# Two routed blocks of the last attention step become the first of fifteen pairs

## The chip, the cores and the metric

The kernel runs on one core of one Trainium2 chip. The metric is the device time of one execution in microseconds (us), lower is better; a kernel's time is the median of its runs. Engines are called by their short names: PE (TensorE, matrix products), DVE (VectorE), ACT (ScalarE), POOL (GpSimd), SP (SyncE, which only starts transfers here).

## What is computed

The input x has 2 batches of 2048 rows of 256 numbers. Two residual blocks follow each other, each with a layer norm ahead of it:

```
x1 = x  + LN(attn(norm(x)))     # q, k, v: two-layer MLPs with gelu; scores masked causally, no softmax
x2 = x1 + ffn(norm(x1))         # row s of a batch goes through one of 8 tiles:
                                #   idx = argmax(pe @ sign(tile_sigs).T);  y = W[idx] @ row + b[idx]
```

The tile of a row depends on its position alone, so it is the same for both batches.

## The kernel before, in words

**Attention in eight steps.** A step takes 512 rows (four chunks of 128); each batch has four steps. While the outputs of step s are made, the q, k and v of step s+1 are made too. The causal sum over earlier chunks is kept as a running state, so each chunk's output is a product with that state plus products with the masked scores of its own step. The last step (`LAST`, number 7) has no step behind it: its four chunk outputs (`last_out(0)` to `last_out(3)`) stand alone at the end of the attention. Every float32 product is made from three reduced ones: each operand is split into a rounded part (made by ACT, a CAST) and the rest (made by DVE), and PE multiplies high by high, high by low and low by high.

**Routing.** A finished row of x1 is normalized only later, so x1 rows are written with their scale and shift into a table in DRAM, sorted by tile. POOL does that with a scatter per chunk (`rows_sorted`, DMA_INDIRECT `sorted_rows<-xres,slot_i`). The table is then read back in blocks of 128 rows, each of one tile: 37 blocks ("slots"), numbered 0 to 36. SP loads them in order (`slot_rows<-sorted_rows`). Blocks 21 to 36 can hold rows of the last step, so SP waits for its two scatters (`EARLY`) before it loads block 21. The last two chunks of the last step (`DENSE`) are not sorted: they go through all eight tiles at the very end, with a mask, and SP writes their results (`dense`, `out_dram<-xres`).

**A block's way.** ACT normalizes it (`slot_norm`), PE transposes it, ACT and DVE split it, PE multiplies it by its tile's weights, DVE adds the product to the x1 rows (`slot_out` for one block, `pair_out` for two), and POOL scatters the finished rows to their places in the output (`slots`, DMA_INDIRECT `out_dram<-h` or `out_dram<-slot_rows`, L1688). Blocks below `AMID` go one at a time, interleaved by hand into the last two attention steps; blocks from `AMID` on go in pairs behind the last output, through several PSUM banks taken in turn. There is one semaphore count for finished work, `y_done`: one for each single block, one for each pair.

**Order.** Each engine's program is written out by hand and every engine runs its own in order; semaphores tie them together. POOL's program in the last step:

```
for n in ns:                                             # slots(ns), L1684
    pool.wait_ge(y_done, n + 1 if n < AMID else AMID + (n - AMID) // 2 + 1)
    pool.indirect_dma_start(out=out_rows, ...            # L1688
...
slots((4, 5, 6))
rstd_out(LAST, (0, 1))     # scale of outputs 0 and 1, waits for DVE's statistics of them
slots((7,))
rstd_x1(LAST, (0, 1))      # scale and shift of x1 rows, waits for DVE's x1_var(LAST, (0, 1))
rstd_out(LAST, (2, 3))
rows_sorted(LAST, (0, 1))  # the two scatters that block 21 waits for
slots((8,))
rstd_x1(LAST, (2, 3))
slots(range(9, SLOTS))     # the other 28 blocks
```

DVE's program there goes `scores_rest(LAST)` (the rest of the masked scores, without which `last_out(0)` can't start), `out_centred(LAST, c)` for each output c, `x1_final`, `x1_stats`, `x1_var` for chunks 0 and 1 and then 2 and 3, with `slot_out` and `slot_rest` of blocks 6 to 8, and from `pair_rest(0)` on the pairs' work, between them. A power on POOL (`rs<-ve,half`, `xres<-ve,half`) is how `rstd_out` and `rstd_x1` take a root.

Of the kernel before, what the change touches and what calls it, by code (L numbers as in the profile page):

```python
# [40 lines left out]
LAST = STEPS - 1  # L41
# [12 lines left out]
FIRST = (STEPS - 2) * CH - NT + 1  # L54
EARLY = (STEPS - 1) * CH - NT + 1

AHEAD, AMID = 6, 9
CLASSES = PER
NOWHERE = 2 * NB * T
FILLS = 16  # L60
# [12 lines left out]
def mk_seq_kernel(nc, x, w1, w2, bias_cols, rows3, sigs2, ffn_w, ffn_b, pe, out):  # L73
# [5 lines left out]
    with ExitStack() as ctx:  # L79
# [221 lines left out]
        def t_bank(n):  # L301
            return sc_ps if n < AHEAD else ring[1]
# [155 lines left out]
        def _(te):  # L458
# [224 lines left out]
            def slot_transposes(n):  # L683
                te.wait_ge(xnb_done, n + 1)
                if n == 0:
                    te.wait_ge(ones_set, 1)
                    te.wait_ge(sc_lo, LAST)
                elif n == AHEAD:
                    te.wait_ge(v_sum, 2 * STEPS)
                else:  # L690
                    te.wait_ge(xb_lo, n)
                for k in range(KC):
                    last = te.transpose(t_bank(n)[:, cols(k)], xn[:, n % CH, cols(k)], ident[:, :])
                last.then_inc(xb_t, 1)

            def slot_products(n):
                te.wait_ge(xb_lo, n + 1)
                if n == 0:
                    te.wait_ge(wf_lo, NT)
                else:  # L700
                    te.wait_ge(y_done, n)
                mm3(w_ps[:, 0:C], [[xb_all[:, n % XB, a, cols(k)] for a in range(2)] for k in range(KC)],
                    [[wf[:, a, k, bass.ds(tiles[n], C)] for a in range(2)] for k in range(KC)]).then_inc(y_ps, 1)
# [92 lines left out]
            last_state(0)  # L796
            last_state(1)
            slot_products(6)
            slot_transposes(7)
            last_out(0)  # L800
            last_out(1)
            last_state(2)
            slot_products(7)
            slot_transposes(8)
            last_out(2)
            last_state(3)
            slot_products(8)
            last_out(3)
            pair_transposes(0)
            pair_transposes(1)  # L810
# [9 lines left out]
        def _(act):  # L820
# [39 lines left out]
            def scores_rounded(s):  # L860
                if s < LAST:
                    act.wait_ge(sc_mask, s + 1)
                else:
                    act.wait_ge(diagonal, CH - 1)
                full = sc32 if s == LAST else sc_ps
                nc.scalar.copy(scT[:, 0, :], full[:, :]).then_inc(sc_hi, 1)
# [70 lines left out]
            def slot_norm(n):  # L937
                if n < SLOTS:
                    act.wait_ge(slot_in[n % LOADS], 16 * (n // LOADS) + 16)
                else:  # L940
                    act.wait_ge(shift3, STEPS + 1)
                if n >= AMID + CH:
                    act.wait_ge(xb_t, AMID + (n - CH - AMID) // 2 + 1)
                elif n >= CH:
                    act.wait_ge(xb_t, n - CH + 1)
                else:
                    act.wait_ge(fill, FILLS * LAST + 2)
                r = row_buf(n) if n < SLOTS else dense_rows(n - SLOTS)
                nc.scalar.activation(xn[:, n % CH, 0:C - 1], r[:, 0:C - 1], ACT.Identity, bias=r[:, SHIFT:SHIFT + 1],
                                     scale=r[:, RSTD:RSTD + 1]).then_inc(xnb_done, 1)  # L950
# [15 lines left out]
            def slot_rounded(n):  # L966
                act.wait_ge(xb_t, n + 1)
                if n == 0:
                    act.wait_ge(res_done, STEPS)
                if n >= XB:  # L970
                    act.wait_ge(y_ps, n - XB + 1)
                nc.scalar.copy(xb_all[:, n % XB, 0, :], t_bank(n)[:, 0:C]).then_inc(xb_hi, 1)

            def last_rounded(j):

                act.wait_ge(diagonal, j + 1)
                w = (CH - 1 - j) * P
                nc.scalar.copy(sc_off[:, 0, off_at[j]:off_at[j] + w], sc_bank[j][:, P:P + w]).then_inc(off_hi, 1)
# [78 lines left out]
            last_rounded(1)  # L1057
            slot_norm(8)
            last_rounded(2)
            slot_norm(9)  # L1060
            scores_rounded(LAST)
            slot_rounded(7)
            slot_norm(10)
            slot_norm(11)
            slot_rounded(8)
            slot_norm(12)
            for m in range(PAIRS + 1):
                pair_rounded(m)
                if m + 2 <= PAIRS:
# [3 lines left out]
        def _(dve):  # L1073
# [309 lines left out]
            def slot_rest(n):  # L1383
                dve.wait_ge(xb_hi, n + 1)
                nc.vector.tensor_tensor(xb_all[:, n % XB, 1, :], t_bank(n)[:, 0:C],
                                        xb_all[:, n % XB, 0, :].bitcast(F32), ALU.subtract).then_inc(xb_lo, 1)
# [153 lines left out]
            last_rest(2)  # L1540
            scores_rest(LAST)
            slot_out(6)
            slot_rest(7)
            out_centred(LAST, 0)
            out_centred(LAST, 1)
            slot_out(7)
            slot_rest(8)
            x1_final(LAST, (0, 1))
            out_centred(LAST, 2)
            x1_stats(LAST, (0, 1))  # L1550
            slot_out(8)
            x1_var(LAST, (0, 1))
            out_centred(LAST, 3)
            pair_rest(0)
# [17 lines left out]
        def _(pool):  # L1572
# [150 lines left out]

            slots((4, 5, 6))
            rstd_out(LAST, (0, 1))
            slots((7,))
            rstd_x1(LAST, (0, 1))
            rstd_out(LAST, (2, 3))
            rows_sorted(LAST, (0, 1))
            slots((8,))  # L1730
            rstd_x1(LAST, (2, 3))
            slots(range(9, SLOTS))

# [52 lines left out]
```

## Time and profile before

| | |
|---|---|
| median of 3 runs | 310.15 us (309.99 to 311.32) |
| the profiled execution | 309.99 us, of which the profile's span is 308.1 us |
| busy share of the span | PE 94%, PEld 84%, DVE 75%, ACT 64%, POOL 53% |
| granted TensorE clock | 0.987 of full speed over the span |

The span runs from the core's first instruction to its last; 1.9 us of the profiled execution lie around it. A busy share is an average over a long attention part, in which PE is nearly always busy, and the last 50 us, in which the engines' parts are different.

### The profile page before, as it was taken

Reading aid. Unit: us, or ns where it says so; the run is one execution under the profiler, and the core shown is the slowest. Engines: PE = TensorE matmul, PEld = TensorE weight load, DVE = VectorE, ACT = ScalarE, POOL = GpSimd, SP = SyncE. Lnnn points to the kernel's source line nnn. Section 1 sums busy time; section 2 is a strip of 40 time slices with the busy share of each in tenths; the row PEclk is TensorE's granted clock in tenths of the full one; section 3 lists DMA queues with packets and bytes.
Section 4 is the critical chain, followed back from the end, with each engine's and each line's share of the span. In section 5 each row is a group of like instructions: output and inputs, shape, how many; then the busy total and the mean of one; then the engine's idle time right before and its main releaser. Section 6 shows DMA issues by size and latency. Waiting matters only on the chain.

```text
span 308.1 us, 5597 instructions
## 1 busy us (share of the span) xinstructions
PE 289.1 (94%) x1874; PEld 258.8 (84%) x1874; DVE 231.5 (75%) x515; ACT 198.3 (64%) x391; POOL 162.9 (53%) x229
## 2 busy tenths in 40 slices
PE   6899999999999999999989999999999998889990
PEld 6778988898789989888978898889898898889970
DVE  4698779789978966986697579758956888767661
ACT  2388567767586778578667866886877554598000
POOL 3710622180469174937544653557364575777771
PEclk9899999999999999999999999999999999999997
DMA  7818960002010311111021100016021251393220
GB/s 200 285 44 255 342 188 34 0 2 68 34 55 17 99 41 37 49 54 37 35 102 38 54 17 0 2 70 181 11 88 37 84 185 60 107 321 136 78 68 18
DMA packets 24193, 27.20 MB, mean 88 GB/s; under 512 B 4643, under 2 KB 22052, under 8 KB 24102
## 3 DMA queue, kind: packets, MB, share of 16 engines
q1 hardware_dynamic: 15750, 13.06, 14.4%
q0 software_dynamic: 3296, 8.46, 7.9%
q10 hardware_dynamic: 5120, 5.33, 5.4%
q8 instruction: 16, 0.26, 0.4%
q14 instruction: 11, 0.09, 0.1%
HBM read 13.72 MB, written 14.03 MB: 90 GB/s over the span
## 4 chain that ended last, share of the span: by engine, by line
PE 61%; DVE 15%; issue 6%; DMA 5%; POOL 5%; ACT 3%; SPq 1%; POOLq 0%; ACTq 0%; DVEq 0%
PE ring L463 36%; PE o_ps L463 8%; PE sc_ps L463 6%; PE s_ps L463 5%; POOL out_dram L1688 4%; DMA w_stage<-w1v 3%; PE ring L557 2%; DVE xres L1179 2%; PE ring L476 2%; DMA sorted_rows<-xres,slot_i 2%; DMA slot_rows<-sorted_rows 1%; DVE xnT L1098 1%; DVE st L1186 1%; PE w_ps L600 1%; PE w_ps L463 1%
## 5 line engine op out<-in xcount | busy, mean ns | idle before, releaser
L463 PE MATMUL ring<-xnT,w_sp 128*128 128x512 f32 x288 | 75.0, 405 | 2.3 <-issue 1.2
L463 PEld LDWEIGHTS ring<-xnT,w_sp 128*128 128x128 f32 x288 | 52.8, 192 | 15.1 <-DVE hT L1103 1.9
L836 ACT ACTIVATE ring<-ring,b_cols 128x512 f32<-128x512 f32 x48 | 31.7, 660 | 24.5 <-PE ring L463 23.3
L463 PE MATMUL ring<-hT,w_sp 128*128 128x512 f32 x192 | 46.4, 396 | 0.0
L1103 DVE TENSOR_TENSOR hT<-ring,hT 128x512 fp32r<-128x512 f32 x48 | 32.6, 684 | 14.1 <-ACT hT L839 13.8
L463 PEld LDWEIGHTS ring<-hT,w_sp 128*128 128x128 f32 x192 | 35.3, 188 | 8.2 <-DVE hT L1103 0.2
L1643 POOL DMA_INDIRECT sorted_rows<-xres,slot_i x30 | 30.7, 1022 | 8.4 <-issue 6.6
L1609 POOL TENSOR_TENSOR vtok<-v,vtok 128x512 fp32r<-128x512 f32 x14 | 17.6, 1278 | 30.7 <-ACT vtok L858 30.6
L1590 POOL TENSOR_SCALAR nm<-mv 128x4 f32<-128x4 f32 x8 | 1.8, 229 | 58.0 <-DVE mv L1085 58.0
L839 ACT CAST hT<-ring 128x512 fp32r<-128x512 f32 x48 | 28.2, 587 | 1.5
L463 PE MATMUL o_ps<-state,qT 128*128 128x256 f32 x174 | 26.5, 289 | 0.0
L1688 POOL DMA_INDIRECT out_dram<-slot_rows x23 | 22.5, 980 | 7.0 <-issue 6.4
L463 PE MATMUL s_ps<-vtok,ktok 128*128 128x256 f32 x168 | 24.9, 284 | 0.0
L463 PEld LDWEIGHTS ring<-w_sp,hT 128*128 128x128 f32 x192 | 23.9, 189 | 0.6
L463 PE MATMUL ring<-w_sp,hT 128*128 128x256 f32 x192 | 24.4, 284 | 0.0
L463 PEld LDWEIGHTS o_ps<-state,qT 128*128 128x128 f32 x174 | 23.3, 189 | 1.3 <-issue 0.3
L1179 DVE SCALAR_TENSOR_TENSOR xres<-cen,rs,xres 128x256 f32<-128x256 f32 x32 | 21.8, 694 | 0.3 <-issue 0.3
L463 PEld LDWEIGHTS s_ps<-vtok,ktok 128*128 128x128 f32 x168 | 22.1, 191 | 0.0
L463 PE MATMUL sc_ps<-qT,kT 128*128 128x128 f32 (+1 forms) x174 | 21.6, 280 | 0.0
L1109 DVE SCALAR_TENSOR_TENSOR qT<-ring,b_cols,qT 128x512 fp32r<-128x512 f32 x16 | 12.0, 750 | 12.3 <-ACT qT L845 12.3
L463 PEld LDWEIGHTS sc_ps<-qT,kT 128*128 128x128 f32 x174 | 20.4, 192 | 0.2
L1151 DVE TENSOR_TENSOR state<-s_ps,state 128x512 fp32r<-128x512 f32 x27 | 18.3, 677 | 2.4 <-ACT state L878 2.4
(211 smaller groups left out, 611.6 us busy)
## 6 DMA issues: line engine op xcount, KB each, us to landing
sorted_rows<-blank ACTq DMA_DIRECT2D x1, 4810.0 KB, 18.2
xt<-x SPq DMA_DIRECT2D x8, 512.0 KB, 3.6
slot_rows<-sorted_rows SPq DMA_DIRECT2D x23, 130.0 KB, 3.1
w_stage<-tile_w SPq DMA_DIRECT2D x8, 256.0 KB, 2.8
h<-sorted_rows SPq DMA_DIRECT2D x14, 130.0 KB, 3.9
hT<-position_table POOLq DMA_DIRECT2D x1, 512.0 KB, 6.7
sorted_rows<-xres,slot_i POOLq DMA_INDIRECT x30, 2.7
row_stage<-rows ACTq DMA_DIRECT2D x1, 384.0 KB, 7.9
```

Of the source, the lines that this page charges most:

```text
L463: last = te.matmul(o, lhs[k][a], rhs[k][c], start=start and k == 0 and i == 0, stop=stop and k == n - 1 and i == 2, skip_group_check=check)
L476: last = te.transpose(ring[k][:, cols(c)], xn[:, c, cols(k)], ident[:, :])
L557: last = te.transpose(ring[(14 + n) % 3][:, cols(i)], k32[:, i % 2, cols(2 * n + i // 2)], ident[:, :])
L836: nc.scalar.activation(full, ring[(2 + m) % 3][:, :], ACT.Gelu, bias=b1c[:, m // 2, m % 2:m % 2 + 1]).then_inc(gelu, 1)
L839: nc.scalar.copy(hT[:, m, 0, :], full).then_inc(h_hi, 1)
L1103: nc.vector.tensor_tensor(hT[:, m, 1, :], ring[(2 + m) % 3][:, :], hT[:, m, 0, :].bitcast(F32), ALU.subtract).then_inc(h_lo_dve, 1)
L1109: nc.vector.scalar_tensor_tensor(out=qT[:, 1, j, :], in0=ring[(8 + j) % 3][:, :], scalar=b2c[:, Q, j:j + 1], in1=qT[:, 0, j, :].bitcast(F3 ...
L1151: nc.vector.tensor_tensor(state[:, 1, :], s_ps[:, :], state[:, 0, :].bitcast(F32), ALU.subtract).then_inc(s_lo, 1)
L1179: nc.vector.scalar_tensor_tensor(out=xres[s % XR][:, c, 0:C], in0=cen[:, c, :], scalar=rs2[:, c:c + 1], in1=xres[s % XR][:, c, 0:C], op0=A ...
L1609: nc.gpsimd.tensor_tensor(vtok[:, 1, 2 * j:2 * j + 2, :], v32[:, 2 * j:2 * j + 2, :], vtok[:, 0, 2 * j:2 * j + 2, :].bitcast(F32), ALU.sub ...
L1643: pool.indirect_dma_start(out=sorted_rows, out_offset=bass.IndirectOffsetOnAxis(ap=at, axis=0), in_=xres[s % XR][:, c, :], in_offset=None) ...
L1688: pool.indirect_dma_start(out=out_rows, out_offset=bass.IndirectOffsetOnAxis(ap=row_buf(n)[:, PLACE:PLACE + 1].bitcast(I32), axis=0), in_= ...
```

## The change

The constant `AMID` goes from 9 to 7. Blocks 7 and 8 are no longer single blocks inside the last step; they are the first pair, and there are 15 pairs where there were 14. In PE's program the outputs follow each other with block 6's product alone among them. On DVE `slot_out` and `slot_rest` of blocks 7 and 8 are gone from between the outputs and the x1 steps, and on ACT the rounding of the scores (`scores_rounded`) moves ahead of a normalization. On POOL the scatters of blocks 7 and 8 both stand behind the last two `rows_sorted`.

```diff
-AHEAD, AMID = 6, 9
+AHEAD, AMID = 6, 7
@@ PE @@
             slot_products(6)
-            slot_transposes(7)
             last_out(0)
             last_out(1)
             last_state(2)
-            slot_products(7)
-            slot_transposes(8)
             last_out(2)
             last_state(3)
-            slot_products(8)
             last_out(3)
@@ ACT @@
             slot_norm(8)
             last_rounded(2)
+            scores_rounded(LAST)
             slot_norm(9)
-            scores_rounded(LAST)
-            slot_rounded(7)
             slot_norm(10)
-            slot_norm(11)
-            slot_rounded(8)
-            slot_norm(12)
@@ DVE @@
             slot_out(6)
-            slot_rest(7)
             out_centred(LAST, 0)
             out_centred(LAST, 1)
-            slot_out(7)
-            slot_rest(8)
             x1_final(LAST, (0, 1))
             out_centred(LAST, 2)
             x1_stats(LAST, (0, 1))
-            slot_out(8)
             x1_var(LAST, (0, 1))
             out_centred(LAST, 3)
@@ POOL @@
             slots((4, 5, 6))
             rstd_out(LAST, (0, 1))
-            slots((7,))
             rstd_x1(LAST, (0, 1))
             rstd_out(LAST, (2, 3))
             rows_sorted(LAST, (0, 1))
-            slots((8,))
+            slots((7, 8))
             rstd_x1(LAST, (2, 3))
             slots(range(9, SLOTS))
```

Line numbers of the changed program are up to 12 lower. The order of instructions on POOL from block 4's scatter on, before (`xres1` are the x1 rows of the last step, `out_0_dram` is the output, `h32` holds blocks 0 to 10):

```order
L1688 DMA out_0_dram<-h32 4096x256 [waits y_done] x3
L1621 TENSOR_TENSOR ve2<-mv2,eps 128x2 [waits o_aggr]
L1623 TENSOR_TENSOR rs2<-ve2,half 128x2 [waits var2]
L1688 DMA out_0_dram<-h32 4096x256 [waits y_done]
L1632 TENSOR_TENSOR xres1<-ve3,half 128x2 [waits var3]
L1635 TENSOR_TENSOR xres1<-nm3,xres1 128x2 [waits rstd3]
L1621 TENSOR_TENSOR ve2<-mv2,eps 128x2 [waits o_aggr]
L1623 TENSOR_TENSOR rs2<-ve2,half 128x2 [waits var2]
L1643 DMA sorted_rows<-xres1,slot_i 4736x260 [waits shift3]
L1643 DMA sorted_rows<-xres1,slot_i 4736x260
L1688 DMA out_0_dram<-h32 4096x256 [waits y_done]
```

The same place on POOL in the changed program:

```order
L1676 DMA out_0_dram<-h32 4096x256 [waits y_done] x3
L1609 TENSOR_TENSOR ve2<-mv2,eps 128x2 [waits o_aggr]
L1611 TENSOR_TENSOR rs2<-ve2,half 128x2 [waits var2]
L1620 TENSOR_TENSOR xres1<-ve3,half 128x2 [waits var3]
L1623 TENSOR_TENSOR xres1<-nm3,xres1 128x2 [waits rstd3]
L1609 TENSOR_TENSOR ve2<-mv2,eps 128x2 [waits o_aggr]
L1611 TENSOR_TENSOR rs2<-ve2,half 128x2 [waits var2]
L1631 DMA sorted_rows<-xres1,slot_i 4736x260 [waits shift3]
L1631 DMA sorted_rows<-xres1,slot_i 4736x260
L1676 DMA out_0_dram<-h32 4096x256 [waits y_done] x2
```

Block 7's output scatter has moved from between the two roots to a place behind the two `sorted_rows` scatters, next to block 8's; both now wait for the first pair's `y_done`.

On ACT, around the rounding of the last step's scores (`scT<-sc32`), before:

```order
L978 CAST ktok<-ring2 128x256 [waits diagonal]
L949 ACTIVATE xn<-h32 128x255 [waits xb_t,slot_in0]
L978 CAST ktok<-ring0 128x128 [waits diagonal]
L949 ACTIVATE xn<-h32 128x255 [waits xb_t,slot_in1]
L866 CAST scT<-sc32 128x512 [waits diagonal]
L972 CAST xb<-ring1 128x256 [waits y_ps,xb_t]
L949 ACTIVATE xn<-h32 128x255 [waits xb_t,slot_in2]
```

And in the changed program:

```order
L974 CAST ktok<-ring2 128x256 [waits diagonal]
L945 ACTIVATE xn<-h32 128x255 [waits xb_t,slot_in0]
L974 CAST ktok<-ring0 128x128 [waits diagonal]
L862 CAST scT<-sc32 128x512 [waits diagonal]
L945 ACTIVATE xn<-h32 128x255 [waits xb_t,slot_in1]
L945 ACTIVATE xn<-h32 128x255 [waits xb_t,slot_in2]
L960 CAST xnT<-ring0 128x512 [waits fill,xb_t]
```

The rounding of the scores has moved ahead of one normalization, and the rounding of block 7 alone (`xb<-ring1`) is gone: blocks 7 and 8 are rounded together in the last row.

On DVE, from the second output's centring to the statistics of the x1 rows, before:

```order
L1169 SCALAR_TENSOR_TENSOR cen<-o_ps1,mv2,row_stage 128x256 [waits o_aggr]
L1391 TENSOR_TENSOR h32<-w_ps,h32 128x256 [waits y_ps]
L1385 TENSOR_TENSOR xb<-ring1,xb 128x256 [waits xb_hi]
L1179 SCALAR_TENSOR_TENSOR xres1<-cen,rs2,xres1 128x256 [waits res_done,rstd2,o_cen]
L1179 SCALAR_TENSOR_TENSOR xres1<-cen,rs2,xres1 128x256
L1164 BN_STATS st2<-s_ps 128x6 [waits o_ready]
L1167 BN_AGGR mv2<-st2 128x2 [waits o_stat]
L1169 SCALAR_TENSOR_TENSOR cen<-s_ps,mv2,row_stage 128x256 [waits o_aggr]
L1186 BN_STATS st3<-xres1 128x6 [waits x1_made]
L1186 BN_STATS st3<-xres1 128x6
L1391 TENSOR_TENSOR h32<-w_ps,h32 128x256 [waits y_ps]
L1197 BN_AGGR mv3<-st3 128x2 [waits stat3,shift3]
```

And in the changed program:

```order
L1161 SCALAR_TENSOR_TENSOR cen<-o_ps1,mv2,row_stage 128x256 [waits o_aggr]
L1171 SCALAR_TENSOR_TENSOR xres1<-cen,rs2,xres1 128x256 [waits res_done,rstd2,o_cen]
L1171 SCALAR_TENSOR_TENSOR xres1<-cen,rs2,xres1 128x256
L1156 BN_STATS st2<-s_ps 128x6 [waits o_ready]
L1159 BN_AGGR mv2<-st2 128x2 [waits o_stat]
L1161 SCALAR_TENSOR_TENSOR cen<-s_ps,mv2,row_stage 128x256 [waits o_aggr]
L1178 BN_STATS st3<-xres1 128x6 [waits x1_made]
L1178 BN_STATS st3<-xres1 128x6
L1189 BN_AGGR mv3<-st3 128x2 [waits stat3,shift3]
```

The additions of blocks 7 and 8 (`h32<-w_ps,h32`) and the split of block 8 (`xb<-ring1,xb`) have left this stretch; nothing else in it has moved.

## Rows read from the trace of the kernel before

**Rows 1.** The page: busy us, share of the span and instructions of each engine

```profile
PE 289.1 (94%) x1874; PEld 258.8 (84%) x1874; DVE 231.5 (75%) x515; ACT 198.3 (64%) x391; POOL 162.9 (53%) x229
```

**Rows 2.** Timeline, end of the span: start, length, engine, line, tiles [idle before]

```profile
301.22 0.98 POOL L1688 DMA_INDIRECT out_dram<-h  x1 [0.30 <-issue]
301.52 0.34 SPq L451 DMA_DIRECT2D out_dram<-xres  x1
```

**Rows 3.** Waits of SP's queue from 300 us on: us, times, longest

```profile
SPq L79 <- PEq L79: 3.4, 1, 3.4
SPq L455 <- DMA out_dram<-h: 2.5, 1, 2.5
```

**Rows 4.** Transfers: issues, KB, us from issue to landing

```profile
out_dram<-xres SPq DMA_DIRECT2D x2, 128.0 KB, 1.7
```

**Rows 5.** POOL by line, 266.4 to 302.2 us: count, busy, mean ns, idle

```profile
L1688 POOL DMA_INDIRECT out_dram<-slot_rows x23 | 22.5, 980 | 7.0 <-issue 6.4 <-DVE slot_rows L1403 0.6
```

**Rows 6.** Timeline of POOL, 250 to 270 us

```profile
254.49 0.19 POOL L1621 TENSOR_TENSOR ve<-mv,eps 128x2 f32<-128x2 f32 x1 [0.66 <-DVE mv L1167]
...
256.06 1.31 POOL L1688 DMA_INDIRECT out_dram<-h  x1 [0.58 <-issue]
259.14 0.72 POOL L1632 TENSOR_TENSOR xres<-ve,half 128x2 f32<-128x2 f32 x1 [1.78 <-DVE ve L1202]
...
260.37 0.70 POOL L1623 TENSOR_TENSOR rs<-ve,half 128x2 f32<-128x2 f32 x1
261.24 1.04 POOL L1643 DMA_INDIRECT sorted_rows<-xres,slot_i  x1 [0.17 <-issue]
262.59 0.96 POOL L1643 DMA_INDIRECT sorted_rows<-xres,slot_i  x1 [0.30 <-issue]
263.86 1.00 POOL L1688 DMA_INDIRECT out_dram<-h  x1 [0.31 <-issue]
...
266.44 1.04 POOL L1688 DMA_INDIRECT out_dram<-h  x1 [0.56 <-issue]
```

**Rows 7.** Timelines of DVE and POOL: two output scatters that waited

```profile
229.87 0.42 DVE L1391 TENSOR_TENSOR h<-w_ps,h 128x256 f32<-128x256 f32 x1
...
231.09 0.99 POOL L1688 DMA_INDIRECT out_dram<-h  x1 [0.96 <-DVE h L1391]
...
237.39 0.41 DVE L1391 TENSOR_TENSOR h<-w_ps,h 128x256 f32<-128x256 f32 x1
...
238.59 1.18 POOL L1688 DMA_INDIRECT out_dram<-h  x1 [2.79 <-DVE h L1391]
```

**Rows 8.** Timelines of ACT, DVE and PE ahead of the first output

```profile
249.84 0.60 ACT L949 ACTIVATE xn<-h 128x255 f32<-128x255 f32 x1
250.34 0.61 ACT L866 CAST scT<-sc 128x512 fp32r<-128x512 f32 x1
...
250.98 0.69 DVE L1142 TENSOR_TENSOR scT<-sc,scT 128x512 fp32r<-128x512 f32 x1 [0.71 <-ACT scT L866]
...
251.82 0.59 PE L463 MATMUL o_ps<-vtok,scT 128*128 128x256 f32 x3 [0.43 <-DVE scT L1142]
```

**Rows 9.** Timeline of DVE, 258 to 264 us

```profile
258.22 0.41 DVE L1391 TENSOR_TENSOR h<-w_ps,h 128x256 f32<-128x256 f32 x1
258.54 0.24 DVE L1197 BATCH_NORM_AGGREGATE mv<-st 128x2 f32<-128x6 f32 x2
...
260.15 0.68 DVE L1395 TENSOR_TENSOR xnT<-ring,xnT 128x512 fp32r<-128x512 f32 x1
261.17 0.93 DVE L1179 SCALAR_TENSOR_TENSOR xres<-cen,rs,xres 128x256 f32<-128x256 f32 x2 [0.34 <-issue]
...
263.28 0.67 DVE L1403 TENSOR_TENSOR h<-ring,h 128x512 f32<-128x512 f32 x1
```

**Rows 10.** Timeline of PE: the first pair's products, and its longest stall

```profile
261.25 1.66 PE L463 MATMUL ring<-wf,xnT 128*128 x12
...
270.72 0.65 PE L715 MATMUL ring<-ident,xn 128*128 128x128 f32 x4 [2.04 <-ACT xn L949]
```

## The prediction, made before the changed kernel ran

> **What bounds the kernel now.** I read the page's busy shares first, then the end of the span, and from there backwards. PE is busy 94% of the span and POOL 53% [rows 1], so one would look at PE. But the question for a change at the end of the program is which of its last transfers lands last, and the timeline of the end shows two: POOL issues its last output scatter from 301.22 to 302.20, and SP issues the second dense block, PE's and DVE's last work, at 301.52 [rows 2]. The dense block lands 1.7 us after its issue [rows 4], so at about 303.2, or 303.6 if one counts from the end of the 0.34 us. SP, free at 301.86, waits 2.5 us for a scatter of POOL, so until about 304.4, and then 3.4 us in the closing barrier [rows 3]. The scatter is the later one by about 0.8 us: POOL's queue sets the end.
>
> How far back does it set it? The 23 scatters from the `slot_rows` buffers take 0.98 us each, and the idle time ahead of them is 7.0 us, that is 0.30 each, put down to "issue", with two of them to DVE at the same length [rows 5]. From block 9's scatter at 266.44 to block 36's at 301.22 [rows 6, 2] there are 27 intervals in 34.78 us, 1.288 each, without a gap. From 266.44 on POOL never waits for anybody. Whatever delays that row of 28 scatters delays the end.
>
> Ahead of it POOL does have spare time: it waits 1.78 us for DVE before the root at 259.14, and block 7's scatter, at 256.06, stands in the same lull, behind the root of the outputs [rows 6]. That scatter costs nothing today.
>
> **The change, part by part.**
>
> *Scores rounded earlier.* On ACT the normalization at 249.84 stands ahead of the rounding of the scores at 250.34 [rows 8]; now the rounding takes its place, 0.50 us earlier. It needs only masks that the cast ahead of it had waited for too. DVE's half follows it at once today (250.98 behind 250.34 + 0.61), and the first output's products follow that after a stall of 0.43 us on PE [rows 8]. So the first output comes 0.50 earlier. PE allows it: block 7's transposes, which stood in this gap, are gone.
>
> *Outputs without blocks between them.* PE's last outputs finish earlier by this and by what is taken out, but PE isn't what the x1 rows wait for: POOL's root waits for DVE's statistics (0.66 us idle, released by `mv`, at 254.49 [rows 6]), and DVE is in order. So this path moves by 0.50. Further on it loses `slot_out(8)`, 0.32 us from its start to that of the aggregation behind it [rows 9]. The aggregation must still wait for the statistics that it reads, so the gain lies between 0 and 0.32; I take 0.10, nearer to 0, as it reads what the instruction just ahead of it writes. The two `slot_rest` and `slot_out(7)` stood in time in which DVE waits for POOL's root anyway: nothing. Sum: POOL's roots and the two row scatters come 0.60 us earlier. The root that ended at 261.07 (260.37 + 0.70) ends at 260.47, the second row scatter at 262.95 instead of 263.55 [rows 6].
>
> *Block 21 on.* PE's longest stall, 2.04 us before 270.72 [rows 10], is the wait for the first block that needs those rows. It ends 0.60 earlier. Behind it stand ten pairs' products and the dense ones, before and after; one more pair now lies ahead of it. PE, and the dense blocks, come out 0.60 earlier. POOL's queue hides that: nothing at the end.
>
> *Block 7's scatter.* It moves from the lull to behind the row scatters: one interval more in the row without gaps, +1.29.
>
> *The wait for the first pair.* Blocks 7 and 8 had `y_done` from single additions; now both wait for `pair_out(0)`. On DVE that stands behind `x1_final(2,3)`, a pair's split and two statistics. Before, from the end of POOL's second root (261.07) to the end of `pair_out(0)` (263.28 + 0.67 = 263.95) it took 2.88 us [rows 6, 9]. DVE's order there is the same, so it ends at 260.47 + 2.88 = 263.35. PE isn't in the way: DVE split the pair from 260.15 to 260.83 and PE's products ran from 261.25 for 1.66 [rows 9, 10]; 0.60 earlier they end at 262.3 at the latest, and the addition starts at 262.68. An output scatter that has to wait for DVE starts 0.80 us after the addition's end: 229.87 + 0.42 to 231.09, 237.39 + 0.41 to 238.59 [rows 7]. So block 7 is scattered at 264.15, where the queue alone would allow 262.95 + 0.31 = 263.26. A gap of 0.89 us. In it queue block 8, the second `rstd_x1` and 28 scatters. The bounds: 0, if POOL prepares the scatter during the row scatters, and 0.89.
>
> *What follows.* From block 8's scatter (263.86) to block 9's (266.44) it takes 2.58 with the root between them [rows 6]. So block 9 goes at 264.15 + 1.29 + 2.58 = 268.02, 1.58 later than before. Scatters out of the lull lasted up to 1.31 instead of 0.98 [rows 6], which might add 0.3; the ones in rows 7 had 0.99 and 1.18; I leave it to the range.
>
> The sum: -0.50 - 0.10 + 1.29 + 0.89 = **+1.6 us** on POOL's row and, as it lands last, on the end. The profiled execution took 309.99, so 311.6; the median of the runs is 0.16 above that execution, so I say 311.7. Half a percent, 1.55 us here, is about what a measurement of this kernel can tell from no change: the forecast lies on that line.
>
> **A rule against the row.** [Rows 1] and [rows 3] point at different engines. The Trainium skill (Perfetto Trace Analysis, Identifying the Most-Contended Engine) says to take the engine with the highest occupancy and to improve it first, with weight loads as PE's measure; by it PE at 84 to 94% would count, and the sum would be the 0.60 that PE gains. By the rows it is +1.6. I follow the rows, since the share is a mean over 308 us and the wait is at the end.
>
> **Rivals.**
>
> *PE decides the end (faster).* If POOL's row had slack that the trace doesn't show, the end would follow the dense blocks: 0.60 earlier, 309.5. For it speaks only PE's share. Against it: SP's 2.5 us wait names the scatter, and the row has no gap to give. It would need scatters that shrink by more than 0.1 us each. This is also the case of the rule above. Chance 0.06.
>
> *No wait for the first pair (no measurable change).* If block 7's scatter starts as the queue allows, the sum is -0.60 + 1.29 = +0.7, 310.8. That takes a `pair_out(0)` that ends by 262.5, so DVE 0.9 faster than the same order was before, or an overlap of the 0.80 with the row scatter. For the second: the 0.80 was seen only on an idle POOL. Chance 0.20, parts of the gap included.
>
> *The outputs gain nothing (slower).* If the stretch from scores to x1 is held by something else (a product, a load of ACT), the 0.60 falls away: +2.2, 312.3; with a stretched first scatter 312.6. For it: none of these waits has been seen alone. Against: each link has its idle time and its releaser. Chance 0.16.
>
> *My forecast*, 311.3 to 312.1, keeps 0.55; the rest, 0.03, is for what I don't see.
>
> **Numbers.** Faster by over half a percent is the first rival alone, 0.06. Within it lie the second rival and the lower part of my forecast, 0.44 together; beyond it the upper part and the third rival, 0.50. The range leaves out the first rival and the far end of the third: 310.6 to 312.5.
>
> **What the profile would show.** Right: POOL's root of the outputs at about 254.0 and no scatter between it and the next root, with more idle time there than 1.78 us; the second row scatter ending near 262.95; then a gap of about 0.9 on POOL, released by DVE's `h`, before block 7's scatter at 264.15; block 9's at 268.0, and from there 1.288 us apart to the end; PE's stall shorter than 2.04 us and its end 0.6 earlier, so that the dense blocks land about 3 us before the last scatter. Wrong: row scatters at the old time, a scatter of block 7 straight behind them, or a row of scatters with gaps, or a last wait of SP that names the dense blocks.

## The result, and the profile after

The changed kernel takes 312.22 us (median of 10 runs, 311.66 to 312.59), the kernel before 310.13 (10 runs beside them on the same chip, 309.99 to 311.32). The ratio is 1.0056, interval 1.0041 to 1.0071: slower, by about the half percent that a measurement here can tell. The profiled execution went from 309.99 to 311.65 us, +1.66 against the +1.6 of the sum; the medians moved by 2.09, inside the range and 0.5 above the predicted 311.7. Single executions differ by about a microsecond: of the kernel before, 3 of the 10 runs lie at 311.25 to 311.32 us and the others at 309.99 to 310.32, and all traces here but one are of executions below their kernel's median.

The busy shares of the page after, which answer to [rows 1]:

```profile
PE 289.2 (93%) x1874; PEld 258.8 (84%) x1874; DVE 231.6 (75%) x513; ACT 198.3 (64%) x390; POOL 162.4 (52%) x229
```

Each engine's busy time is within 0.5 us of what it was. The 1.66 us come from when things happen. The timeline of the changed kernel on POOL, 253 us to the end (start, length, engine, line, tiles, and in brackets the idle time ahead and what ended it), answers to [rows 6, 2]:

```profile
253.91 0.19 POOL L1609 TENSOR_TENSOR ve<-mv,eps 128x2 f32<-128x2 f32 x1 [0.36 <-DVE mv L1159]
258.48 0.70 POOL L1620 TENSOR_TENSOR xres<-ve,half 128x2 f32<-128x2 f32 x1 [3.57 <-DVE ve L1194]
...
259.68 0.70 POOL L1611 TENSOR_TENSOR rs<-ve,half 128x2 f32<-128x2 f32 x1
260.55 1.04 POOL L1631 DMA_INDIRECT sorted_rows<-xres,slot_i  x1 [0.18 <-issue]
261.90 0.96 POOL L1631 DMA_INDIRECT sorted_rows<-xres,slot_i  x1 [0.30 <-issue]
264.07 1.00 POOL L1676 DMA_INDIRECT out_dram<-h  x1 [1.21 <-DVE h L1395]
265.37 0.99 POOL L1676 DMA_INDIRECT out_dram<-h  x1 [0.30 <-issue]
267.93 1.04 POOL L1676 DMA_INDIRECT out_dram<-h  x1 [0.54 <-issue]
...
302.69 0.98 POOL L1676 DMA_INDIRECT out_dram<-h  x1 [0.30 <-issue]
```

The lull between the first root of the outputs and the first root of x1 is empty: 3.57 us idle where it was 1.78 with block 7's scatter in it. The row scatters run at 260.55 and 261.90, 0.69 earlier than in [rows 6]. Then POOL stands still for 1.21 us until DVE's `h`, scatters blocks 7 and 8, makes a root, and from block 9 at 267.93 goes to 302.69 in 27 intervals of 1.287 us without a gap. Block 9 was at 266.44: it is 1.49 later, and the last scatter is 1.47 later.

On the three engines that lead there, in the same trace, the scores are rounded at 249.75 (250.34 in [rows 8]), and the first pair's addition ends at 263.26 (263.95 in [rows 9]). PE reaches block 21's transposes at 269.67 without a stall, where [rows 10] has them at 270.72 behind 2.04 us of idle time, and SP issues the second dense block at 300.50 (301.52 in [rows 2]):

```profile
249.75 0.63 ACT L862 CAST scT<-sc 128x512 fp32r<-128x512 f32 x1
...
250.41 0.69 DVE L1134 TENSOR_TENSOR scT<-sc,scT 128x512 fp32r<-128x512 f32 x1 [0.23 <-ACT scT L862]
...
262.59 0.67 DVE L1395 TENSOR_TENSOR h<-ring,h 128x512 f32<-128x512 f32 x1
...
251.25 0.59 PE L463 MATMUL o_ps<-vtok,scT 128*128 128x256 f32 x3 [0.17 <-DVE scT L1134]
...
269.67 0.66 PE L715 MATMUL sc_ps<-ident,xn 128*128 128x128 f32 x4
...
300.50 0.34 SPq L451 DMA_DIRECT2D out_dram<-xres  x1
```

What comes after the last scatter was read too simply in the prediction. Here is the closing line of both kernels (line 79 is the program's close; what follows an engine's name is its last instruction, with its duration in ns as lowest, median and highest, and the start of the first and the last of them). Before:

```profile
L79 POOLq DRAIN  x1: 16797/16797/16797, 291.0 to 291.0; - x1
L79 SPq DRAIN  x1: 7/7/7, 304.6 to 304.6; - x1
```

After, with SP's waits of the same stretch (total us, times, longest) from the view of waits, which answer to [rows 3]:

```profile
L79 POOLq DRAIN  x1: 19293/19293/19293, 290.0 to 290.0; - x1
L79 SPq DRAIN  x1: 7/7/7, 305.1 to 305.1; - x1
```

```profile
SPq L79 <- PEq L79: 4.4, 1, 4.4
SPq L455 <- DMA out_dram<-h: 4.0, 1, 4.0
```

POOL's drain ends at 291.0 + 16.8 = 307.8 before and at 290.0 + 19.3 = 309.3 after, and right behind it the span ends, 308.1 and 309.5. The last scatter ended at 302.20 and 303.67, so the drain takes 5.6 us beyond it in both. SP, which waited for the dense blocks and for the scatters, was through at 304.6 and 305.1: 3.2 and 4.2 us ahead of POOL. SP's end moved by 0.5, the drain's end by 1.5 and the span by 1.4. The wait of SP on which the prediction's first step rested ends before the close does; POOL's own drain ends the program.

### The profile page after: what moved, and what is told of

Read it like the earlier page. It is cut to its first block, busy times and chain, and to the rows that moved or that the text cites. A ratio compares the mean times of both kernels' runs of the same rounds, so it can differ in the third digit from the quotient of the medians.

```text
span 309.5 us, 5591 instructions
## 1 busy us (share of the span) xinstructions
PE 289.2 (93%) x1874; PEld 258.8 (84%) x1874; DVE 231.6 (75%) x513; ACT 198.3 (64%) x390; POOL 162.4 (52%) x229
## 4 chain that ended last, share of the span: by engine, by line
PE 67%; DVE 15%; issue 5%; POOL 5%; DMA 3%; ACT 2%; SPq 0%; POOLq 0%; DVEq 0%; ACTq 0%
PE ring L463 38%; PE o_ps L463 10%; PE s_ps L463 6%; PE sc_ps L463 6%; POOL out_dram L1676 4%; DMA w_stage<-w1v 3%; PE w_ps L463 2%; PE ring L557 2%; DVE xres L1171 2%; PE ring L476 2%; DVE xnT L1090 1%; DVE st L1178 1%; PE w_ps L600 1%; PE ring L715 1%; DVE w_sp L1315 1%
```

## The experiments

Twelve runs were made: ten edited kernels, and the changed kernel and one of the ten a second time. Each stands beside runs of the kernel before on the same chip, and the ratios are to those. Line numbers shift by a few from kernel to kernel.

**One part alone: block 7's scatter moved, nothing else.** Kernel before, on POOL:

```diff
             rstd_out(LAST, (0, 1))
-            slots((7,))
             rstd_x1(LAST, (0, 1))
...
-            slots((8,))
+            slots((7, 8))
             rstd_x1(LAST, (2, 3))
```

> The kernel before, with one edit on POOL: block 7's scatter stands behind the two row scatters, next to block 8's; the block itself is still added alone and early, so nothing waits for it. Theory (POOL's row of scatters sets the end): the row begins at the same 263.86 us and has one scatter more, so block 9 goes at 267.7 instead of 266.4 and the end is 1.29 us later, about 311.4. Rival (PE and the dense blocks set the end): no change, 310.1. Rival (the wait for the first pair makes the whole loss): no change either, since no pair is waited for.

Measured: 311.37 us against 310.18, ratio 1.0035 (1.0021 to 1.0049), +1.19. POOL's timeline in this kernel:

```profile
259.26 0.70 POOL L1632 TENSOR_TENSOR xres<-ve,half 128x2 f32<-128x2 f32 x1 [3.66 <-DVE ve L1202]
...
265.26 0.99 POOL L1688 DMA_INDIRECT out_dram<-h  x1 [0.30 <-issue]
267.82 1.04 POOL L1688 DMA_INDIRECT out_dram<-h  x1 [0.54 <-DVE slot_rows L1403]
...
302.61 0.98 POOL L1688 DMA_INDIRECT out_dram<-h  x1 [0.30 <-issue]
```

One scatter of some 1 us, which had run in idle time, now costs the program its full interval: block 9 goes at 267.82, 1.38 later than in [rows 6], and the last scatter is 1.39 later. (0.13 of it this trace has before the edit: block 4's scatter is at 250.18, and at 250.05 in the kernel before. What the edit moved is 1.25.) PE's and DVE's instructions are those of the kernel before. A kernel that PE bounds would not have moved.

**One part alone: the scores rounded earlier.** Kernel before, on ACT:

```diff
             last_rounded(2)
+            scores_rounded(LAST)
             slot_norm(9)
-            scores_rounded(LAST)
```

> The kernel before, with one edit on ACT: the rounding of the last step's scores stands ahead of one normalization. Theory: the first output, POOL's roots, the row scatters and with them the whole row of output scatters come 0.50 us earlier, about 309.6. Rival (the outputs are held by something else and gain nothing): 310.1, POOL's first root at 254.5 as before.

Measured: 309.74 us, ratio 0.9989 (0.9973 to 1.0004), -0.44: no difference by the interval. POOL:

```profile
254.15 0.19 POOL L1621 TENSOR_TENSOR ve<-mv,eps 128x2 f32<-128x2 f32 x1 [0.55 <-DVE mv L1167]
...
262.25 0.96 POOL L1643 DMA_INDIRECT sorted_rows<-xres,slot_i  x1 [0.30 <-issue]
...
266.10 1.04 POOL L1688 DMA_INDIRECT out_dram<-h  x1 [0.56 <-issue]
```

The second row scatter and block 9 stand 0.34 earlier than in [rows 6], 0.04 of which this trace has at block 4 already: 0.30 from the scores. In the changed kernel the row scatters moved by 0.69, 0.08 of it at block 4 already, so 0.61 in all. The 0.30 does not carry over to the changed kernel, as here block 7's split still stands ahead of the first output's statistics. DVE now waits 0.20 for ACT's half of it, and the statistics follow it:

```profile
251.79 0.42 DVE L1385 TENSOR_TENSOR xb<-ring,xb 128x256 fp32r<-128x256 f32 x1 [0.20 <-ACT xb L972]
252.13 0.42 DVE L1164 BATCH_NORM_STATS2 st<-o_ps 128x6 f32<-128x256 f32 x1
```

These statistics start at 252.45 in the kernel before and at 251.88 in the changed one, which has no such split. What the scores are worth without it is seen where they are put back, two experiments on.

**The wait for the first pair, shortened.** Changed kernel, on DVE:

```diff
             pair_rest(1)
+            pair_out(0)
             x1_stats(LAST, (2, 3))
-            pair_out(0)
             x1_var(LAST, (2, 3))
```

> The changed kernel, with one edit on DVE: the addition of the first pair stands ahead of the statistics of x1 rows 2 and 3. Theory (POOL waits for that addition): it ends 0.6 us earlier, as soon as PE's products are there (262.0 us), block 7 goes at 263.5 instead of 264.1, and the end is 0.6 us earlier than the changed kernel's, about 311.6. Rival (the gap is POOL's own preparation behind the row scatters, or the end isn't POOL's): as the changed kernel, 312.2, with the gap still 1.2 us.

Measured: 311.70 us, ratio 1.0049 (1.0031 to 1.0066), 0.5 under the changed kernel. DVE and POOL:

```profile
261.95 0.69 DVE L1395 TENSOR_TENSOR h<-ring,h 128x512 f32<-128x512 f32 x1
...
263.45 1.00 POOL L1676 DMA_INDIRECT out_dram<-h  x1 [0.69 <-issue]
```

The addition ends 0.62 earlier, at 262.64, and block 7's scatter follows 0.81 behind that end, as it did 0.81 behind 263.26 in the changed kernel; the gap is 0.69 instead of 1.21. So the gap is this wait, and POOL does not prepare the scatter under the row scatter ahead.

**The scores put back.** Changed kernel with the ACT order of before:

```diff
             last_rounded(2)
-            scores_rounded(LAST)
             slot_norm(9)
+            scores_rounded(LAST)
             slot_norm(10)
```

> The changed kernel, with one edit on ACT undone: the rounding of the scores stands behind a normalization again. Theory: the first output, the row scatters, the first pair's addition and the row of output scatters come 0.5 us later, about 312.7. Rival (the outputs gain nothing from the earlier scores, what came earlier came from the blocks taken out): as the changed kernel, 312.2.

Measured: 312.64 us (312.15 to 313.31), ratio 1.007 (1.0047 to 1.0094): +0.4 on the changed kernel. On POOL's row of the profiled execution this is the second row scatter:

```profile
262.31 0.96 POOL L1631 DMA_INDIRECT sorted_rows<-xres,slot_i  x1 [0.30 <-issue]
```

It starts 12.42 behind block 4's scatter (249.89). In the changed kernel these two are 11.93 apart (249.97 and 261.90), in the kernel before 12.54. So without block 7 in the way the earlier scores are worth 0.49, and the blocks taken out 0.12; the prediction had 0.50 and 0.10. A second execution of this kernel, the last run of the next experiment, has 12.43 (250.23 and 262.66).

The profiled execution, at 312.89, also showed something not asked for. Its timeline, PE, then DVE, then POOL:

```profile
260.71 2.92 PE L463 MATMUL ring<-wf,xnT 128*128 x12 [1.03 <-DVE xnT L1387]
...
263.68 0.69 DVE L1395 TENSOR_TENSOR h<-ring,h 128x512 f32<-128x512 f32 x1 [0.60 <-PE ring L463]
...
265.18 1.00 POOL L1676 DMA_INDIRECT out_dram<-h  x1 [1.91 <-DVE h L1395]
```

The first pair's twelve products took 2.92 us; they took 1.66 in [rows 10] and 1.69 in the changed kernel. Its windows (us; us of PE, the PEclk column is the granted clock as a share of full speed) show why:

```profile
258.00:259.00 1.00, 0.00 (x0) 0.00 (x0) 0.82 (x6) 1.00 (x3) 0.12 (x1) 1.00 0.00 0
260.00:261.00 1.00, 0.29 (x1) 0.29 (x2) 0.69 (x2) 1.00 (x3) 0.75 (x3) 0.69 0.00 0
261.00:262.00 1.00, 1.00 (x6) 1.00 (x6) 1.00 (x3) 0.89 (x2) 1.00 (x1) 0.50 0.00 0
262.00:263.00 1.00, 1.00 (x6) 1.00 (x6) 1.00 (x3) 0.00 (x0) 0.70 (x2) 0.50 0.37 133
```

Columns: window, its length, then the busy time and instructions of PE, PEld, DVE, ACT and POOL, the granted clock, the DMA share and its GB/s. PE waited for ACT's normalization of the third pair (`xn`) and then for DVE's half of the first pair (`xnT`), and behind these two stalls the clock stood at 0.50, the lower of its two levels (1.2 of 2.4 GHz), while the pair's products ran. DVE's addition then waited 0.60 for PE, and block 7 went some 0.7 later than DVE's order alone would have it. The changed kernel has the same two stalls, which the next rows show (PE, changed kernel):

```profile
258.61 0.66 PE L715 MATMUL ring<-ident,xn 128*128 128x128 f32 x4 [1.23 <-ACT xn L945]
260.31 1.69 PE L463 MATMUL ring<-wf,xnT 128*128 x12 [1.05 <-DVE xnT L1387]
```

In its profiled execution the products behind them took 1.69, and the granted clock was 1.00 there. The question was whether other executions lose 0.7 here, which would explain why the medians moved by more than the profiled executions.

**The stalls filled.** Changed kernel, eight transposes of the identity into an idle buffer at each of the two places:

```diff
             pair_transposes(1)
+            for i in range(8):
+                te.transpose(ring[2][:, 0:P], ident[:, :], ident[:, :])
             for m in range(PAIRS):
                 if m + 2 <= PAIRS:
                     pair_transposes(m + 2)
+                if m == 0:
+                    for i in range(8):
+                        te.transpose(ring[2][:, 0:P], ident[:, :], ident[:, :])
                 pair_products(m)
```

> The changed kernel, with PE's two stalls ahead of the first pair's products (1.23 and 1.05 us) filled by eight transposes of the identity each, into a bank that those products overwrite. In the profiled execution of the variant with late scores the granted clock fell to 0.5 behind these stalls and the first pair's products took 2.9 us instead of 1.7. Theory (in a part of the executions of the changed kernel the clock falls there too, and that is why its runs spread from 311.66 to 312.59 while its profiled one took 311.65): the upper half of the runs goes, the median is about 311.7, the spread a few tenths. Rival (the spread has another cause): median 312.2, spread as before; if the transposes delay the pairs, more.

Measured: 311.59 us (311.35 to 311.87; before 309.96), ratio 1.0054 (1.0041 to 1.0068). The stalls are filled, to 0.35 and 0.17 us:

```profile
256.94 1.04 PE L808 MATMUL ring<-ident 128*128 128x128 f32 x8
258.34 0.66 PE L715 MATMUL ring<-ident,xn 128*128 128x128 f32 x4 [0.35 <-ACT xn L950]
...
260.03 1.69 PE L463 MATMUL ring<-wf,xnT 128*128 x12 [0.17 <-DVE xnT L1392]
```

The changed kernel itself, run again beside it, took 312.03 (311.61 to 312.60), and its profile was meant to catch an execution that takes longer:

> The changed kernel once more, unchanged, beside the one with filled stalls on the same chip, and for a second profiled execution. Median 312.2 by its first ten runs, spread 311.6 to 312.6. If the profiled execution is one of the slower ones (over 312.2), the theory expects a clock of 0.5 behind the two stalls and a first scatter of block 7 later than 264.1 us; the rival expects the same rows as before up to the last scatter.

It caught the fastest of its five, 311.61, with block 7 again 1.21 behind the row scatters, at 264.04.

So filling the stalls took 0.44 off the median, and no run of the filled kernel was over 311.87, where the changed one reaches 312.6. That agrees with the clock as the cause; it doesn't show it, since no longer execution of the changed kernel was seen in a trace. The two profiled executions, 311.35 and 311.61, differ by 0.26, and that stands already at block 4's scatter (249.69 and 249.96), ahead of the filled stalls; from there to block 7's it is 14.10 and 14.08. Two more runs asked the same of the kernel with its scores put back, with the stalls filled and as it was:

> The variant of the changed kernel with late scores (312.64 us, 312.15 to 313.31, clock 0.5 behind PE's two stalls in its profiled execution), with the two stalls filled by eight transposes of the identity each. Theory (the clock falls behind the stalls in some executions): no run over 312.4, median about 312.1, clock 1.0 through the first pairs. Rival: 312.6, spread as before.

> The variant with late scores once more, beside the filled one on the same chip. By its first runs 312.6, 312.15 to 313.3; where the profiled execution is over 312.6, theory expects a clock under 1 around the first pair's products, where it is under 312.4 a clock of 1.

Filled: 312.48, runs of 312.11, 312.41, 312.45, 312.50, 313.72 and 313.85. Unfilled: 312.74 (312.55 to 313.12). The two runs at 313.7 and 313.9 came with the stalls filled, so long executions are not explained by the stalls alone. The profiled ones of both had full clock at the pair. That the clock accounts for the extra 0.4 us of the median stays open.

**What ends the program: fewer scatters.** Changed kernel, where the scatters of blocks 34 to 36 are left out:

```diff
             sp.wait_ge(sent[0], 16 * REUSED)
-            sp.wait_ge(sent[1], 16 * (SLOTS - REUSED))
+            sp.wait_ge(sent[1], 16 * (SLOTS - 3 - REUSED))
...
-            slots(range(9, SLOTS))
+            slots(range(9, SLOTS - 3))
```

> The changed kernel without the output scatters of the last three blocks (34 to 36), so those rows of the output are not written; all else is as it was. Theory (POOL's row sets the end): POOL's last scatter ends 3.86 us earlier, at 299.8, and the end falls back to the dense blocks, which SP issues at 300.5: about 3 us earlier than the changed kernel, 309.2. Rival (PE and the dense blocks set the end): as the changed kernel, 312.2.

Measured: 307.98 us (307.60 to 308.27), 4.05 under the 312.03 of the changed kernel beside it; ratio to before 0.9939 (0.9923 to 0.9954). The expectation missed: the end did not stop at the dense blocks. Timeline of the end:

```profile
298.88 0.98 POOL L1676 DMA_INDIRECT out_dram<-slot_rows  x1 [0.30 <-issue]
300.43 0.34 SPq L451 DMA_DIRECT2D out_dram<-xres  x1
```

and its closing line:

```profile
L79 POOLq DRAIN  x1: 17237/17237/17237, 288.0 to 288.0; - x1
L79 SPq DRAIN  x1: 7/7/7, 302.3 to 302.3; - x1
```

The last scatter ends at 299.86, half a microsecond before the last dense block is even issued. SP is through with the dense block at 302.3, and the span still closes with POOL's drain, at 305.2, 5.4 behind POOL's last scatter. Three scatters of 1.287 us are 3.86; all of it came off.

**More work on PE.** Changed kernel, the last dense product made twice, 1.40 us more on PE and a dense block that much later:

```diff
+                if i == NT - 1:
+                    mm3(pair_y(PAIRS + i)[:, :], [[pair_xb(PAIRS, a)[:, cols(2 * e + k)] for a in range(2)] for k in range(KC)],
+                        [[wf[:, a, k, 2 * g * C:2 * g * C + 2 * C] for a in range(2)] for k in range(KC)])
                 mm3(pair_y(PAIRS + i)[:, :], [[pair_xb(PAIRS, a)[:, cols(2 * e + k)] for a in range(2)] for k in range(KC)],
```

> The changed kernel with PE's last dense product made twice into the same bank, 1.40 us more work on PE, on the way of the dense blocks alone. Theory (the dense blocks land about 3 us ahead of the last scatter): nothing, 312.2. Rival (PE and the dense blocks set the end): 1.40 more, 313.6.

Measured: 312.05 us (311.72 to 312.97) against 312.03 of the changed kernel beside it, ratio to before 1.0077 (1.0061 to 1.0092). DVE's last dense block waits 1.73 for PE instead of some 0.33, and the scatters stand where they stood:

```profile
301.17 1.07 DVE L1412 SCALAR_TENSOR_TENSOR xres<-o_ps,w_stage,xres 128x256 f32<-128x256 f32 x2 [1.73 <-PE o_ps L463]
...
302.77 0.98 POOL L1679 DMA_INDIRECT out_dram<-h  x1 [0.30 <-issue]
```

1.40 us more on the engine that is busy 93% of the span cost nothing.

**A version with the lull used.** Kernel before, with the scores early, blocks 7 and 8 both in the lull, the first pair's addition earlier (and the fourth one's, and block 8's products on PE, each ahead of its neighbour) and the root of x1's rows 2 and 3 behind block 14. DVE's addition of block 8 and the first pair's, then POOL:

```diff
             x1_final(LAST, (0, 1))
+            slot_out(8)
             out_centred(LAST, 2)
             x1_stats(LAST, (0, 1))
-            slot_out(8)
             x1_var(LAST, (0, 1))
...
             pair_rest(1)
+            pair_out(0)
             x1_stats(LAST, (2, 3))
-            pair_out(0)
...
-            slots((7,))
+            slots((7, 8))
             rstd_x1(LAST, (0, 1))
             rstd_out(LAST, (2, 3))
             rows_sorted(LAST, (0, 1))
-            slots((8,))
+            slots(range(9, 15))
             rstd_x1(LAST, (2, 3))
-            slots(range(9, SLOTS))
+            slots(range(15, SLOTS))
```

> The kernel before, blocks 7 and 8 alone as there, with POOL's spare time used: scores rounded early on ACT; block 8's product a step earlier on PE and its addition ahead of the third output on DVE, so that POOL scatters it behind block 7 in the lull before the x1 root; the first pair's addition ahead of the statistics of x1 rows 2 and 3 on DVE, and the fourth pair's ahead of the next split; the root of x1 rows 2 and 3 behind block 14 on POOL. Theory (POOL's row sets the end): the row scatters come at about the time of the variant with early scores plus 0.4 us, 28 scatters and one root follow without a gap from 264.0 us on, POOL's last scatter starts at 300.0 instead of 301.2 and the time is about 308.9, 0.8 less than with early scores alone. Rival (PE and the dense blocks bind once POOL gives way): 309.7, as with early scores alone.

Measured: 309.64 us, ratio 0.9989 (0.9977 to 1.0002): no difference that can be measured, and the expectation missed. POOL:

```profile
257.75 0.98 POOL L1691 DMA_INDIRECT out_dram<-h  x1 [0.59 <-issue]
...
263.00 0.96 POOL L1646 DMA_INDIRECT sorted_rows<-xres,slot_i  x1 [0.30 <-issue]
264.62 1.00 POOL L1691 DMA_INDIRECT out_dram<-h  x1 [0.66 <-issue]
```

Block 8 did go into the lull. But its addition, `slot_out(8)`, had to move ahead of the third output on DVE for that; the second row scatter came at 263.00, 0.75 behind the kernel with the scores alone (0.12 of it stands at block 4 already), and the first pair's scatter waited again. A scatter into idle time is free only if what it needs is.

**A version with one wait less.** Kernel before with the scores early; POOL makes only the root of x1's rows 2 and 3, and DVE the shift that followed it:

```diff
+            def last_shift():
+                these, x1 = slice(2, 4), xres[LAST % XR]
+                dve.wait_ge(rstd3, STEPS + 1)
+                nc.vector.tensor_tensor(x1[:, these, SHIFT], nm3[:, these], x1[:, these, RSTD], ALU.mult
+                                        ).then_inc(shift3, 1)
...
             pair_rest(3)
+            last_shift()
...
                                         ).then_inc(rstd3, 1)
+                if part > STEPS:
+                    return
                 pool.wait_ge(rstd3, part)
```

> The kernel before with the scores rounded early on ACT, and one edit more: the shift of x1 rows 2 and 3 (a product of two numbers a row, 0.20 us) is made on DVE behind the fourth pair's split, so that on POOL only the power stands between block 8's scatter and block 9's. With early scores alone these two scatters were 2.59 us apart. Theory (POOL's row sets the end; POOL prepares a scatter, 0.5 us, only once its own wait for the power is over, and that wait goes with the shift): 2.0 us apart, and the end 0.55 us earlier, about 309.2. Rival (a scatter behind a power is prepared as late in any case): 0.2 us earlier at most, 309.5. Rival (PE and the dense blocks bind by now): 309.7, as with early scores alone.

Measured: 308.98 us (308.68 to 310.45) against 309.97, ratio 0.9967 (0.9950 to 0.9985): faster than the kernel before by a third of a percent. POOL:

```profile
263.43 1.00 POOL L1697 DMA_INDIRECT out_dram<-h  x1 [0.30 <-issue]
264.41 0.78 POOL L1639 TENSOR_TENSOR xres<-ve,half 128x2 f32<-128x2 f32 x1
265.37 1.04 POOL L1697 DMA_INDIRECT out_dram<-h  x1 [0.18 <-DVE slot_rows L1409]
...
300.13 0.98 POOL L1697 DMA_INDIRECT out_dram<-h  x1 [0.31 <-issue]
```

From block 8's scatter to block 9's it takes 1.94 us instead of 2.58, and the last scatter is at 300.13, 1.09 earlier than in [rows 2]: 0.64 from this, 0.30 from the scores as above, and 0.13 that this trace has at block 4's scatter already. The median follows with 0.99.

## Why the prediction came out as it did, step by step

**POOL's row of scatters sets the end: right.** It was only argued from the row without gaps; now it is shown from three sides. One scatter more in the row costs +1.19, three fewer give 4.05, and 1.40 us more on PE give 0. The rival in which PE decides is out. The Trainium skill (Perfetto Trace Analysis, Identifying the Most-Contended Engine) says to improve the engine with the highest occupancy first. By that rule the change would have gained 0.60, and it lost 2.09, so the measurement decides against it here. Occupancy in the last stretch alone misleads as well: from 266.4 to 302.2 us before the change, PE is busy 31.95 us and POOL 27.51.

**How the end hangs on that row: wrong.** The prediction said that the scatter "is the later one by about 0.8 us", from the landing of SP's dense block at 303.2 to 303.6 against the end of SP's wait for the scatter at 304.4. That is a comparison of two things neither of which ends the program. The close is POOL's own drain, 5.4 to 5.7 us behind the end of its last scatter in both kernels and in all twelve runs, and SP is through 3.2 us ahead of it before the change and 4.2 after. The margin was mis-sized, 0.8 where it is 4.2 to 4.6: from the dense block's landing at 303.2 to 303.6 to the drain's end at 307.8. Even with three scatters less, SP is through with the dense block at 302.3 and POOL's drain still ends last, at 305.2. The sentence that the dense blocks would land "about 3 us before the last scatter" names the wrong event for the same reason. It did not hurt the sum, as the row was the bound on either reading, but it made the rival look nearer than it was, and it spoiled the expectation for the three scatters.

**The lead of the row scatters, -0.60: right, in sum and in parts.** They moved by 0.69, of which 0.08 stands already in block 4's scatter (249.97 against 250.05). Of the 0.61, the scores are 0.49 (forecast 0.50) and the blocks that left the stretch 0.12 (forecast 0.10), by the changed kernel with its scores put back. The two do not simply add: in the kernel before, the scores alone give 0.30 on POOL's row (0.44 in the median, where the interval reaches past no change), since block 7's split is then in the way. The prediction's condition, that what stood of block 7 in this gap is gone, was needed.

**Block 21 on, 0.60 earlier: wrong in size, without effect.** PE's stall is not shorter but gone. Block 21's transposes go 1.05 earlier, at 269.67, and the second dense block is issued 1.02 earlier. POOL's queue hides it, as the prediction said.

**Block 7's scatter, +1.29: right.** Alone +1.19 in the median and +1.25 on the row.

**The wait for the first pair, +0.89: right.** The queue alone would have let block 7 go at 261.90 + 0.96 + 0.30 = 263.16; it went at 264.07, 0.91 later. Forecast were 264.15 and 0.89. With the addition moved up 0.62, the scatter follows by the same 0.62. The rival in which POOL prepares the scatter under the row scatter is out. So is the one in which the outputs gain nothing, by the 0.61 above.

**Sum: +1.6 forecast; +1.47 on the last scatter, +1.66 on the profiled executions, +2.09 in the medians.** The sum is the one of the profiled execution. The prediction set the median 0.16 above it, as in the kernel before; it is 0.57 above. So 312.22 lies beyond the 311.3 to 312.1 of its forecast and beside the 312.3 of its third rival, and only the trace, with its lead of 0.61, tells these two apart. The rest of the median, about 0.4, belongs to other executions than the profiled one, which was the fastest of its kernel. The clock behind PE's two stalls is the one candidate that was seen (once, with the scores put back). Filled stalls took 0.44 off one kernel and 0.26 off the other, whose two slowest runs it does not explain. What would settle it, the trace of an execution from the upper half of the changed kernel's range, was not got.

## What to carry to other kernels

Ask first which engine's last instruction closes the span, and follow that engine's queue back to its last idle time; the busiest engine and the longest wait of another queue can both be beside the point. Work that stands in idle time of that queue is free, and costs its whole interval once it is moved out of it. When single results are merged into a group, look at what waits in order behind the first scatter of the group: here 0.9 us passed to 30 scatters. And a part of a change, tried alone in the old kernel, can be held by something that the change removes: the earlier scores gave 0.30 there and 0.49 in the new one, so it pays to take the part out of the new kernel as well.

## What the runs showed of the hardware

- POOL's drain ends 5.4 to 5.7 us behind the end of its last indirect scatter, and the program with it. The Trainium skill (Perfetto Trace Analysis, DMA Instruction — SWDGE (GPSIMD)) says that the profiled end of such an instruction is when its descriptors are made, not when the data has moved. The trace agrees that the row's end is not the landing: SP's wait for the last scatter ends at 304.4 before, 2.2 us behind the row's end at 302.20, and at 304.8 after, 1.2 us behind 303.67. What fills the rest of the 5.6 us no run here shows.
- An indirect scatter that waits for another engine's addition starts 0.80 to 0.81 us behind that addition's end, one that follows POOL's own root and shift 0.54 to 0.56 us behind the shift. With the shift on DVE, the scatter followed the root 0.18 us behind its end.
- Behind two stalls of about 1 us each on PE, the granted clock once stood at 0.50 for the next products, which took 2.92 us instead of 1.69; the same order in other executions kept the full clock.
